# Cross attention in half chunks with gathered exact products, a reordered tail, and parts of the scan moved into the stage before it

## The chip, the cores and the metric

One core of a Trainium2 chip runs the whole program. Its engines run their own instruction streams and meet at semaphores: TensorE (PE, with its weight loads PEld), VectorE (DVE), ScalarE (ACT), GpSimd (POOL), and SyncE (SP), which issues the DMA transfers. The metric is device time in microseconds (us), the median over runs.

## The reference

A block of the Perceiver kind: `x` is 8 x 32 x 512 (256 tokens), the context 8 x 512 x 512. Each step adds to `x` what a sublayer makes of its layer norm:

```
x += cross_attention_0(norm(x), ctx, mask)      # 32 heads of 128, 8 key heads, keys and queries RMS-normed
x += self_attention(norm(x));  x += gated_ffn(norm(x))
x += cross_attention_1(norm(x), ctx)            # keys and values of context and of the latents themselves
x += scan(norm(x))                              # as below
x += octonion_ternary_ffn(norm(x))

# cross attention: q = rms(x Wq), k = rms(kv Wk), v = kv Wv
#   out = softmax(q k^T / sqrt(128) (+ mask)) v, then out @ Wo
# scan: u, gate = split(x W_in);  u = silu(conv4(u) + b)
#   dt, Bm, Cm = rms each of split(u Wx);  delta = softplus(dt Wdt + dt_bias)
#   state = exp(delta A) * state + (delta u) Bm;  y = state . Cm        (32 steps)
#   out = ((y + u D) * silu(gate)) @ W_out
```

The two cross attentions are called L0 and L1 here. Everything is in fp32.

## The kernel before

**Products.** Large products are split: both operands are stored as a high and a low half of type fp32r, and `split_matmul` (lines 67 to 69) makes three matmuls of them (hi hi, hi lo, lo hi). ACT makes the high half by a copy, POOL or DVE the low one by a subtraction. Small products and all turns (transposes by the identity) are done exactly in fp32: `turn_keys`, `turn_probs`, `weigh` (probabilities by values), and the latent scores of L1.

**Cross attention (`stage_context`).** Batch by batch, the 512 context rows come in four chunks of 128. For a chunk, `project_k(0)`, `project_k(1)`, `project_v(0)`, `project_v(1)` each make four of the eight heads: 12 matmuls of 512 columns. Keys go through a chain: ACT squares (line 611), DVE sums (L675), POOL raises to the power -1/2 (L771), DVE scales (`khat`, L683), TensorE turns (L824), ACT copies into `kT`. Beside the chunks of batch b run the eight heads of batch b-1, two per chunk: `scores` (split, with `k_hi`, `k_lo` made for one head at a time), on DVE mask and row maximum (L693), on ACT the exponentials (L625), on DVE normalise, then `turn_probs`, a DVE copy and `weigh`. The order of TensorE within a chunk is written out by hand:

```
scores(h) | project_k(0) | weigh(h-1) | project_k(1) | turn_probs(h) | project_v(0) | turn_keys(0)
scores(h+1) | weigh(h) | project_v(1) | turn_keys(1) | turn_probs(h+1)
```

Every engine runs this through `over_batches`: batches 0 and 1 written out, then a hardware loop of three passes over pairs of batches. The high half of a chunk (`make_hi`, L606) and the low one (`make_lo`, L765) are made a chunk ahead, except for the first chunk of a loop pass, where they are made at its start.

**Tail and out projection.** After the last chunk the eight heads of the last batch are left, one by one (the scores unsplit), with DVE copying and normalising, ACT doing the exponentials and the first eight `wo` weight halves (L970), POOL their low halves. Each batch's outputs go to DRAM. Then a stage of its own, `stage_accumulate` with the class `Accumulate`, loads them back group by group (one head group of four, in 256 KB pieces), splits rows and weights, and makes the 64 products of the two token tiles, 192 matmuls.

**Scan inputs (`stage_scan_inputs`).** Norm, then the product with W_in in eight pairs of 128-channel blocks (weights in four groups; low halves of groups 2 and 3 on POOL, L1483). For the first four pairs ACT copies the product to SBUF (`mi_ux`, L1474), DVE makes the four taps of the convolution from there (L1515, L1518), ACT the silu. The last four give the gate.

**Scan (`stage_scan`).** The product with Wx (L1626, 32 small matmuls), the norm of dt, Bm, Cm (ACT, DVE, POOL, DVE L1780), turns (L1631), ACT copies, store of Bm and Cm to DRAM (L1607) and their loads, broadcast to all partitions. After these in SP's queue come the ternary weights of the last sublayer (`m_gate`, `m_up`) and then w_out, whose high halves ACT makes (L1709). delta and its parts are made pair by pair (biased, three ACT logs, steps with the product `du` on DVE). The scan goes over 8 channel blocks in 4 pieces each: ACT makes dA (L1705), POOL x (L1751, the first two pieces on DVE), DVE scans (L1843, L1837), DVE or POOL multiplies by C (L1850, L1735), TensorE sums (L1647), DVE finishes (L1818, L1823).

The order of the work is set by each engine's instruction order alone, and by the semaphores; there is no planner.

## Time and profile before

| what | value |
|---|---|
| median of 3 runs (lowest, highest) | 1743.61 us (1739.43, 1746.68) |
| the profiled execution, its span | 1745.53 us, 1743.8 us |
| busy share of the span: PE, PEld, DVE, ACT, POOL | 90%, 75%, 54%, 42%, 35% |
| first cross attention: contexts, tail, out projection (us from the start) | 74 to 576, to 606, 612 to 660 |
| second cross attention: the same | 872 to 1407.5, to 1436, 1441.6 to 1488.7 |
| scan inputs, scan | 1491.8 to 1532.8, to 1698.6 |

A window or timeline counts in us from the start of the span; "<-" behind an idle time names the instruction that ended it. "x4" counts instructions that stand in one row because nothing else of that engine comes between. A row of TensorE gives an end that is modelled, so its starts are the surer number. The page's row of granted clock (PEclk) is 9 or 10 tenths over nearly all of the span, and lower behind each tail and in the scan.

### The profile page before, as it was taken

The page shows a single profiled execution, that of the slowest core. Times are in us where ns is not written, and L with a number is a line of the kernel's source. Part 1 is how long each engine was busy: PE and PEld are TensorE (multiplying, and loading weights), DVE is VectorE, ACT ScalarE, POOL GpSimd, SP SyncE. Part 2 cuts the span into 40 slices and gives each one's busy share as a digit, 9 for nine tenths or more (in the row PEclk, how much of TensorE's full clock was granted, in tenths as well). Part 3 has the DMA queues.
Part 4 walks back from the last instruction along what each step waited for, and adds up shares of the span by engine and source line. Part 5 has one row for each costly group of instructions (what it writes and reads, how often), then busy time and mean ns, then how long its engine had stood idle before and what let it go on. Part 6 is the DMA issues. An engine that isn't in the chain of part 4 may idle for free. (4 is left out here: it accounts for less than half of the span.)

```text
span 1743.8 us, 23597 instructions
## 1 busy us (share of the span) xinstructions
PE 1563.4 (90%) x8286; PEld 1309.6 (75%) x8286; DVE 941.4 (54%) x1648; ACT 731.5 (42%) x1419; POOL 604.7 (35%) x578
## 2 busy tenths in 40 slices
PE   7899999999999796698999999999999989755678
PEld 5678888888888575687778888888878877644557
DVE  6625555555555666438524444545444565647972
ACT  6434444444444353337434343434333435335532
POOL 2224443443443300022233334333334330226952
PEclk9999999999999998798999999999999999866798
DMA  8400101100111073419331122031121207341002
GB/s 289 151 31 19 43 19 37 42 28 26 42 36 55 31 235 132 172 38 329 101 103 37 42 52 69 12 80 54 25 69 51 66 25 241 109 196 53 19 7 77
DMA packets 99941, 141.56 MB, mean 81 GB/s; under 512 B 20512, under 2 KB 64704, under 8 KB 95760
## 3 DMA queue, kind: packets, MB, share of 16 engines
q1 hardware_dynamic: 99856, 140.43, 25.2%
q8 instruction: 53, 0.87, 0.2%
q14 instruction: 32, 0.26, 0.0%
HBM read 118.88 MB, written 29.88 MB: 85 GB/s over the span
## 5 line engine op out<-in xcount | busy, mean ns | idle before, releaser
L67 PE MATMUL x_c_kp<-x_w_hi,x_ct_hi 128*128 128x512 f32 x512 | 209.1, 408 | 10.6 <-POOL x_ct_lo L765 7.2
L67 PE MATMUL x_c_vp<-x_w_hi,x_ct_hi 128*128 128x512 f32 x512 | 211.3, 413 | 2.0 <-ACT x_c_vv L620 2.0
L771 POOL TENSOR_TENSOR x_c_krr<-x_c_kms,minus_half 128x4 f32<-128x4 f32 x128 | 128.9, 1007 | 214.6 <-DVE x_c_kms L678 214.6
L69 PE MATMUL x_c_kp<-x_w_hi,x_ct_lo 128*128 128x512 f32 x512 | 201.8, 394 | 0.0
L68 PE MATMUL x_c_kp<-x_w_lo,x_ct_hi 128*128 128x512 f32 x512 | 201.2, 393 | 0.0
L69 PE MATMUL x_c_vp<-x_w_hi,x_ct_lo 128*128 128x512 f32 x512 | 200.5, 392 | 0.0
L68 PE MATMUL x_c_vp<-x_w_lo,x_ct_hi 128*128 128x512 f32 x512 | 200.2, 391 | 0.0
L620 ACT ACTIVATE x_c_vv<-x_c_vp 128x512 f32<-128x512 f32 x128 | 76.6, 599 | 289.8 <-PE x_c_vp L69 289.8
L765 POOL TENSOR_TENSOR x_ct_lo<-x_ct_raw,x_ct_hi 128x512 fp32r<-128x512 f32 x62 | 79.5, 1282 | 288.2 <-ACT x_ct_hi L606 288.2
L611 ACT ACTIVATE x_c_ksq<-x_c_kp 128x512 f32<-128x512 f32 x128 | 76.5, 598 | 201.2 <-PE x_c_kp L69 201.2
L776 POOL TENSOR_TENSOR x_c_k_lo<-x_c_kT,x_c_k_hi 128x512 fp32r<-128x512 f32 x114 | 147.1, 1291 | 0.0
L854 PE MATMUL x_c_op<-x_c_pT,x_c_vv 128*128 128x128 f32 x1024 | 137.3, 277 | 0.9 <-DVE x_ocur L714 0.9
L854 PEld LDWEIGHTS x_c_op<-x_c_pT,x_c_vv 128*128 128x128 f32 x1024 | 130.5, 191 | 8.1 <-DVE x_c_pT L710 1.3
L683 DVE TENSOR_TENSOR x_c_khat<-x_c_kp,x_c_krr 128x512 f32<-128x512 f32 x128 | 88.0, 687 | 88.8 <-POOL x_c_krr L771 88.8
L1647 PE MATMUL sc_yp<-sc_hc,ident 128*128 128x256 f32 x256 | 77.0, 471 | 57.0 <-POOL sc_hc L1735 32.2
L675 DVE TENSOR_REDUCE x_c_kss<-x_c_ksq 128x4 f32<-128x512 f32 x128 | 86.3, 674 | 64.9 <-ACT x_c_ksq L611 64.8
L67 PEld LDWEIGHTS x_c_kp<-x_w_hi,x_ct_hi 128*128 128x128 f32 x512 | 97.2, 190 | 30.7 <-issue 12.7
L1647 PEld LDWEIGHTS sc_yp<-sc_hc,ident 128*128 128x128 f32 x256 | 61.4, 244 | 72.9 <-POOL sc_hc L1735 35.0
L69 PEld LDWEIGHTS x_c_kp<-x_w_hi,x_ct_lo 128*128 128x128 f32 x512 | 96.5, 189 | 21.3
L69 PEld LDWEIGHTS x_c_vp<-x_w_hi,x_ct_lo 128*128 128x128 f32 x512 | 96.1, 188 | 21.8
L67 PEld LDWEIGHTS x_c_vp<-x_w_hi,x_ct_hi 128*128 128x128 f32 x512 | 96.4, 188 | 20.5 <-ACT x_c_vv L620 3.9
L68 PEld LDWEIGHTS x_c_kp<-x_w_lo,x_ct_hi 128*128 128x128 f32 x512 | 97.1, 190 | 18.4
(307 smaller groups left out, 3535.5 us busy)
## 6 DMA issues: line engine op xcount, KB each, us to landing
x_ct_raw<-ctxT SPq DMA_DIRECT2D x64, 256.0 KB, 2.8
x_o_raw<-wo SPq DMA_DIRECT2D x64, 256.0 KB, 6.0
x_q_raw<-wq SPq DMA_DIRECT2D x14, 1024.0 KB, 7.3
x_q_raw<-wkv SPq DMA_DIRECT2D x8, 1024.0 KB, 7.8
q_scratch<-x_ocur SPq DMA_DIRECT2D x32, 256.0 KB, 2.8
x_c_qcur<-q_scratch SPq DMA_DIRECT2D x16, 512.0 KB, 4.3
o_scratch<-x_ocur SPq DMA_DIRECT2D x16, 512.0 KB, 3.0
x_o_oraw<-o_scratch SPq DMA_DIRECT2D x32, 256.0 KB, 3.6
```

The source lines that it names most:

```text
L67: pe.matmul(out, a_hi, b_hi, start=first, stop=False)
L68: pe.matmul(out, a_hi, b_lo, start=False, stop=False)
L69: return pe.matmul(out, a_lo, b_hi, start=False, stop=last)
L611: act.activation(ksq[:], kp[j][:], ACT.Square).then_inc(ksq_done, 1)
L620: act.activation(vv[:, par, t, j * COLS:(j + 1) * COLS], vp[:], ACT.Copy).then_inc(v_done, 1)
L675: dve.tensor_reduce(kss[:, j, :], ksq[:].rearrange("p (g n) -> p g n", g=GRP), AX.X, ALU.add).then_inc(kss_done, 1)
L683: dve.tensor_tensor(khat[:, j, :].rearrange("p (g n) -> p g n", g=GRP), kp[j][:].rearrange("p (g n) -> p g n", g=GRP), krr[:, j, :].unsque ...
L765: pool.tensor_tensor(ct_lo[:, slot], ct_raw[:, slot], ct_hi[:, slot].bitcast(F32), ALU.subtract).then_inc(ct_lo_done, 1)
L771: pool.tensor_tensor(krr[:, j, :], kms[:, j, :], c.minus_half[:, 0:GRP], ALU.pow).then_inc(krr_done, 1)
L776: pool.tensor_tensor(k_lo[:], kT[:, par, j, :], k_hi[:].bitcast(F32), ALU.subtract).then_inc(head_lo_done, 1)
L854: last = pe.matmul(op[:, 0:P], vv[:, par, k, j * HD:(j + 1) * HD], pT[:, slot, k * P:(k + 1) * P], start=k == 0, stop=k == CHUNKS - 1 and ...
L1647: last = pe.matmul(yp[k % 2][:], c.ident[:], hc[:, (PIECES * k + q) % HR, n, :], start=q == n == 0, stop=q == PIECES - 1 and n == PN - 1)
```

## The change

All of the following is one diff.

(a) `stage_context` works in half chunks x = 0, 1. Exact products stand together, the softmax of a head runs one head and its weighing two heads behind its scores:

```
project_k(n,x) | scores(h) | [L1: turn_latents(h-1)] | project_v(n,x) | weigh(h-2) | turn_probs(h-1) | turn_keys(n,x)
```

ACT, POOL and SP run straight code for all 32 chunks instead of the loop (DVE and TensorE keep it); `make_hi` and `make_lo` are always a chunk ahead; the masked scores `sm` have two slots.

(b) The tail: ACT copies the turned probabilities and normalises, makes two weight halves a head, and for the first four heads the high half of the rows of outputs; POOL makes 16 low weight halves. TensorE makes the first 16 products of the out projection (groups 0 to 3, token tile 0) between the heads. The class `OutProjection` replaces `Accumulate` there: outputs come back in four transfers of 1 MB, into the space of `kT` and `vv`, and the weights take four slots in the space of the key weights.

(c) The scan inputs: the first tap is made on ACT from PSUM, taps 1 to 3 on DVE from PSUM; the small loads are in two parts; the product with Wx, its norm, turns and copies and the store of Bm and Cm come into this stage, the product between pairs 5 and 6.

(d) The scan: delta's products lie in other PSUM banks, all biases come first, the logs and steps of later pairs are placed behind the first pieces of dA and of the scan, `du` of pairs 1 to 3 is made on POOL, and DVE makes one early piece of x instead of two. The order of the loads in SP's queue is as it was.

```diff
 # stage_context, TensorE
-                for t in range(CHUNKS):
-                    n, h, j, slot = chunk_no(pair, par, t), head_no(pair, par, t), t * HPC, t % 2
...
+                for t in range(CHUNKS):
+                    n, slot = chunk_no(pair, par, t), t % 2
                     pe.wait_ge(ct_lo_done, n + 1)
+                    for x in range(2):
+                        i = t * HPC + x
+                        h = head_no(pair, par, i)
+                        project_k(n, x, slot)
+                        if valid(h):
+                            scores(h, place(par, i))
+                        if with_latents and valid(h - 1):
+                            turn_latents(h - 1, 1 - x)
+                        project_v(n, x, slot)
+                        if valid(h - 2):
+                            weigh(h - 2, x, place(par, i - 2))
+                        if valid(h - 1):
+                            turn_probs(h - 1, 1 - x)
+                        turn_keys(n, x)
 # stage_context, ACT
+            for n in range(B * CHUNKS):
+                for x in range(2):
+                    h = head_no(0, 0, n * HPC + x)
+                    if n or x:
+                        keys(n - (1 - x), 1 - x)
+                    if x == 0 and n + 1 < B * CHUNKS:
+                        make_hi(n + 1)
+                    square(n, x)
+                    if h + 1 >= 0:
+                        head_hi(h + 1)
+                    if h >= 0:
+                        exps(h)
+                    values(n, x)
...
+            for j in range(KVH):
+                h = last + j
+                last_probs(h - 2)
+                last_normalise(h - 1)
+                for at in range(PER * j, PER * (j + 1)):
+                    proj.weight_hi(act, at)
+                exps(h)
+                if j < EARLY:
+                    proj.rows_hi(act, j, 0)
 # stage_context, DVE
+                        if valid(h - 3):
+                            outputs(h - 3, place(par, i - 3))
+                        if valid(h - 1):
+                            normalise(h - 1, 1 - x)
+                        if valid(h - 2):
+                            probs(h - 2, x)
+                        key_sums(n, x)
+                        if valid(h):
+                            row_max(h, x)
+                        if with_latents and valid(h - 1):
+                            latents(h - 1, 1 - x)
+                        key_scale(n, x)
 # stage_context, TensorE's tail
+                scores(h, (1, j), split=j == 0)
...
+                if j >= LAG:
...
+                    early_products(PER * (j - LAG), 1)
+                turn_probs(h - 1, (j - 1) % 2, True)
+                if j >= LAG:
+                    early_products(PER * (j - LAG) + 1, 1)
+                weigh(h - 2, j % 2, place(0, j - 2), True)
 # stage_out_projection, TensorE
+            for g in range(KVH):
+                for t in range(1 if g < EARLY else 0, TT):
+                    for k in range(DC):
+                        last = proj.product(pe, g, t, k)
 # stage_scan_inputs, ACT and DVE
-                act.activation(ux[:, m % 2], pj[m % 4][:], ACT.Copy).then_inc(ux_done, 1)
+                    last = act.activation(acc[:, m % 2, cols], pj[m % 4][:, cols], ACT.Identity,
+                                          scale=conv_w[:, ch, MK - 1:MK], bias=conv_b[:, ch:ch + 1])
...
-                            x3 = ux[:, b, k * TOK:(k + 1) * TOK].rearrange("p (b t) -> p b t", b=B)
+                        x3 = pj[m % 4][:, k * TOK:(k + 1) * TOK].rearrange("p (b t) -> p b t", b=B)
 # stage_scan_inputs, TensorE
+            for m in range(half_pairs + 2):
+                project(m)
+            pe.wait_ge(u_done, half_pairs)
...
+                    last = pe.matmul(par[:, t * MSP:(t + 1) * MSP], u[:, k, t * P:(t + 1) * P], wx[:, k, :],
+                                     start=k == 0, stop=k == MC - 1)
...
+            for m in range(half_pairs + 2, pairs):
+                project(m)
 # stage_scan, POOL
+                    if k == 1 and q == 0:
+                        inputs(1)
+                    if k >= 2 and k % 2 == 1 and q == 2 and k < MC - 1:
+                        inputs(k // 2 + 1)
 # stage_scan, ACT and DVE
-    EARLY = 2
+    EARLY = 1
+            logs(0)
+            logs(1)
...
+                    if at < 2:
+                        logs(2 + at)
...
+                    if at == 0:
+                        steps(1)
+                        dve.wait_ge(d_done, 2)
+                    if at == 1:
+                        steps(2)
+                        steps(3)
+                        dve.wait_ge(d_done, MC // 2)
```

## Rows read from the trace of the kernel before

**Rows 1.** Windows: length, PE, PEld, DVE, ACT, POOL busy (count), PEclk, DMA share, GB/s

```profile
576.44:605.90 29.46, 21.50 (x127) 14.51 (x125) 22.95 (x50) 11.51 (x26) 10.20 (x8) 1.00 0.05 19
576.44:660.10 83.66, 68.94 (x319) 52.22 (x317) 49.41 (x90) 35.50 (x66) 10.20 (x8) 0.94 0.45 139
1407.50:1488.70 81.20, 72.36 (x362) 57.59 (x360) 46.59 (x91) 35.41 (x66) 10.14 (x8) 0.96 0.45 143
1545.40:1574.80 29.40, 10.77 (x24) 7.67 (x24) 14.39 (x22) 8.96 (x17) 6.94 (x3) 0.56 0.89 352
1574.80:1698.60 123.80, 84.23 (x296) 67.88 (x296) 106.80 (x73) 58.16 (x140) 94.28 (x50) 0.80 0.05 13
```

**Rows 2.** TensorE's timeline in L0: start, length, line, result and operands

```profile
289.64 1.05 PE L854 MATMUL x_c_op<-x_c_pT,x_c_vv 128*128 128x128 f32 x8
...
305.59 1.05 PE L854 MATMUL x_c_op<-x_c_pT,x_c_vv 128*128 128x128 f32 x8
...
317.22 0.60 PE L824 MATMUL x_c_ktp<-ident,x_c_khat 128*128 128x128 f32 x4
317.66 0.60 PE L847 MATMUL x_c_ptp<-ident,x_c_pr 128*128 128x128 f32 x4
318.01 0.48 PE L67 MATMUL x_c_scp<-x_c_k_hi,x_c_q_hi 128*128 128x512 f32 x1
318.33 0.40 PE L68 MATMUL x_c_scp<-x_c_k_lo,x_c_q_hi 128*128 128x512 f32 x1
318.56 0.40 PE L69 MATMUL x_c_scp<-x_c_k_hi,x_c_q_lo 128*128 128x512 f32 x1
320.50 0.49 PE L67 MATMUL x_c_kp<-x_w_hi,x_ct_hi 128*128 128x512 f32 x1 [1.54 <-POOL x_ct_lo L765]
```

**Rows 3.** TensorE's waits in L0, then in L1: sum in us, times, longest

```profile
PE x_c_kp L67 <- POOL x_ct_lo L765: 4.6, 3, 1.5
...
PE x_c_kp L67 <- POOL x_ct_lo L765: 2.6, 2, 1.3
PE x_c_scp L67 <- issue: 2.5, 1, 2.5
```

**Rows 4.** Timeline of TensorE and DVE in the first batch of L0

```profile
103.61 0.39 PE L69 MATMUL x_c_kp<-x_w_hi,x_ct_lo 128*128 128x512 f32 x1
...
115.97 0.39 PE L69 MATMUL x_c_kp<-x_w_hi,x_ct_lo 128*128 128x512 f32 x1
...
106.68 0.69 DVE L683 TENSOR_TENSOR x_c_khat<-x_c_kp,x_c_krr 128x512 f32<-128x512 f32 x1 [1.12 <-POOL x_c_krr L771]
```

**Rows 5.** Groups of ACT and DVE: busy us, mean ns, idle before

```profile
L970 ACT ACTIVATE x_w_hi<-x_o_raw 128x512 fp32r<-128x512 f32 x64 | 40.2, 629 | 32.6 <-DMA x_o_raw<-wo 31.2
L625 ACT ACTIVATE x_c_pr<-x_c_sm,x_c_nmax 128x512 f32<-128x512 f32 x64 | 46.3, 724 | 84.1 <-DVE x_c_nmax L693 84.1
...
L693 DVE TENSOR_REDUCE x_c_nmax<-x_c_sm 128x1 f32<-128x512 f32 x64 | 43.9, 687 | 2.2
```

**Rows 6.** TensorE's timeline at the start of the scan

```profile
1532.90 7.06 PE L1626 MATMUL sc_h<-m_wx,m_u 128*128 128x64 f32 x32 [3.33 <-PEq L1423]
1543.70 0.40 PE L1631 MATMUL sc_h<-ident,mp_n 128*32 128x128 f32 x1 [3.74 <-DVE mp_n L1780]
```

**Rows 7.** Timeline of SP's queue and of ACT in the scan

```profile
1545.17 0.32 SPq L1607 DMA_DIRECT2D bc_scratch<-mp_bcT  x1
...
1574.85 0.63 ACT L1709 ACTIVATE sc_w_hi<-sc_w_raw 128x512 fp32r<-128x512 f32 x1 [16.75 <-DMA sc_w_raw<-wout]
```

**Rows 8.** GpSimd's timeline in the scan inputs and in the scan

```profile
1509.76 4.68 POOL L1483 TENSOR_TENSOR mi_wl<-mi_raw,mi_wh 128x2048 fp32r<-128x2048 f32 x1 [15.44 <-ACT mi_wh L1455]
...
1600.85 2.35 POOL L1751 TENSOR_TENSOR sc_x<-m_du,m_b 128x1024 f32<-128x1024 f32 x1 [1.28 <-DVE sc_hs L1837]
```

**Rows 9.** DVE's timeline in the scan inputs: two runs of six taps

```profile
1508.24 6.84 DVE L1518 SCALAR_TENSOR_TENSOR mi_acc<-mi_ux,m_conv_w,mi_acc 128x248 f32<-128x248 f32 x6
...
1515.76 2.62 DVE L1518 SCALAR_TENSOR_TENSOR mi_acc<-mi_ux,m_conv_w,mi_acc 128x248 f32<-128x248 f32 x6
```

More of the change, by code:

```diff
@@ L471, in stage_context @@
     HPC = KVH // CHUNKS
+    assert HPC == 2
     with ExitStack() as st:
@@ L590, in _ @@
-            if spread:
-                for b in range(B):
-                    run(b // 2, b % 2)
-            else:
-                over_batches(sp, run)
-            for g in range(proj.ahead):
-                proj.load(sp, g)
-            store(B // 2, 0)
-            store(B // 2, 1)
+                if b >= 2:
+                    store(b - 2)
+                load_chunk(b, 3)
+            for g in range(2):
+                proj.load_weights(sp, g)
+            sp.wait_ge(s_ready, last)
@@ L759, in _, with make_lo @@
-            outputs(last + KVH - 1, 1, KVH - 1)
+            for j in range(KVH + 3):
+                h = last + j
+                if j <= KVH:
+                    reciprocal(h - 1, (j - 1) % 2)
+                outputs(h - 3, place(0, j - 3))
+                if j < KVH:
+                    row_max(h, j % 2)
+                if 2 <= j < EARLY + 2:
+                    dve.wait_ge(o_ready, last)
+                    proj.rows_lo(dve, j - 2, 0)
         @block.gpsimd
         def _(pool):
-            def make_lo(n, slot):
+            def make_lo(n):
@@ new lines, in _ @@
+                dve.wait_ge(acc0_done, m + 1)
+                for tap in range(1, MK):
+                    if tap > 1:
+                        dve.wait_ge(conv_done, taps)
+                    for k in range(2):
+                        ch = 2 * m + k
+                        x3 = pj[m % 4][:, k * TOK:(k + 1) * TOK].rearrange("p (b t) -> p b t", b=B)
+                        a3 = acc[:, b, k * TOK:(k + 1) * TOK].rearrange("p (b t) -> p b t", b=B)
+                        last = dve.scalar_tensor_tensor(out=a3[:, :, tap:], in0=x3[:, :, :Q - tap],
+                                                        scalar=conv_w[:, ch, MK - 1 - tap:MK - tap],
+                                                        in1=a3[:, :, tap:], op0=ALU.mult, op1=ALU.add)
+                        end = tap == MK - 1 and k == 1
+                        last.then_inc(acc_done if end else conv_done, 1)
+                        taps += not end
```

900 lines of the change are left out of this document (449 added, 451 removed).

## The prediction

> **What bounds the kernel now.** I read the page's summary first (TensorE busy 90% of the span, no other engine over 54%), then the windows of the stages [rows 1], TensorE's timeline in one chunk of the first cross attention [rows 2], and its waits over both cross attentions [rows 3]. The profiled execution took 1745.53 us (span 1743.8), 1.9 above the median of the runs, 1743.61; I sum against the profiled one and take the sum off the median. What a measurement of this kernel can tell from no change is about 0.5%, 8.7 us.
>
> In a steady chunk TensorE never stops. The same weigh starts 15.95 us apart; a 512-column split matmul starts 0.23 after the one before, a block of four exact turns takes 0.44 before another exact block and 0.35 before a split one, but then the first split matmul takes 0.32 [rows 2]. So 54 split matmuls at 0.2275 to 0.23 (12.3 to 12.4) and 32 exact ones at 0.11 (3.5) make up 15.8 to 15.9 of the 15.95. Only its edges leave time: waits of 4.6 us in three places and 2.6 in two for x_ct_lo, one "issue" of 2.5 [rows 3]. Elsewhere TensorE does not bound: in the first tail it is busy 21.50 of 29.46, after the store of b and c 10.77 of 29.40 beside 352 GB/s of DMA, and in the rest of the scan DVE is busy 106.80 of 123.80 [rows 1].
>
> **Half chunks, steady part.** Exact work and split work stay the same in number; two exact runs per chunk replace five (L0), four replace six (L1). What an edge between the kinds costs: 0.35 + 0.32 stands against 0.44 + 0.23, which is nothing; the slowest reading is 0.32 - 0.23 = 0.09 per run [rows 2]. Three runs x 28 attended chunks x 0 to 0.09 is 0 to 7.5 us in L0, two thirds of it in L1. The whole chunk leaves some 0.035 a run; I take 3 and 2.
>
> Loop edges: ACT and GpSimd make the halves of every chunk one ahead in straight code, so the five waits go. At one such edge the next matmul starts 1.94 after the one before, 1.71 more than usual (318.56 to 320.50 [rows 2]), beside the 1.5 of the wait view; three give 5.0, the L1 pair 2.6 [rows 3]. TensorE itself keeps its loop, so of the 2.5 issue I credit half, 1.3 (bounds 0 and 2.5).
>
> The Trainium skill, "Runtime: NRT & Kernel Launch", section "Instruction fetch mechanics", says that a taken branch out of the fetched pages breaks the sequential prefetch, so an engine stalls at it. By that rule each of the loop's edges would show it on TensorE, and the sum would be some 10 us worse were they all hidden under the x_ct_lo waits today; the trace shows one issue wait only [rows 3], so I keep the half.
>
> **The first batch pays.** With no attention beside it, turn_keys(x) now follows project_v(x) directly. Today the last k matmul starts at 103.61 and khat is done at 106.68 + 0.69 = 107.37: a chain of 3.76 (square, sums, the power, scale). One split matmul and twelve of project_v are 0.23 + 2.73 = 2.96. TensorE will stand 0.8 to 0.85 in each half; a chunk becomes 13.5 instead of 12.35 (103.61 to 115.97) [rows 4], 4 x 1.2 = +4.8, and some 0.4 in the first attended half: +5.2 for each layer (bounds +3 to +7).
>
> In a steady half scores (0.69), weigh and turn (1.3) stand there too: TensorE reaches turn_keys at 2.73 + 0.69 + 2.73 + 0.89 + 0.44 = 7.5 us after the half began, khat should be ready at 2.5 + 3.76 = 6.3, or 6.7 with row_max ahead of key_scale on DVE (each piece 0.69) [rows 4, 5]. Margin 0.8 in L0, about 1.6 in L1, whose half is longer: no stall. Both contexts: L0 -3 -5 +5.2 = -2.8; L1 -2 -2.6 -1.3 +5.2 = -0.7.
>
> **Tail and out projection.** Today 83.66 (L0) and 81.20 (L1) from the last chunk to the end of the product [rows 1]. New: the 16 products of groups 0 to 3 with the first token tile (48 of the 192 matmuls of both tiles, 48 x 0.23 = 11.0) go between the heads, and ACT is now the serial engine: per head two weight_hi, one probability copy, one normalise and, for four heads, a rows_hi at 0.629 each, and exps at 0.724 + 0.19: 5 x 0.63 + 0.91 = 4.06, or 3.43 without rows_hi [rows 5]. TensorE needs 21.50/8 = 2.7 plus two products (6 x 0.23 = 1.38), 4.07. So about 4.06 a head, 32.5, the drain of the last two heads 5.8, the block edge and the first product 2.7: 41. Then 144 matmuls x 0.2275 = 32.8 (192 are 43.7 today), about 1 more at the low clock after the edge: 75, against 83.66: -9 (bounds -5 with 0.5 more a head, -12 at 3.7). In L1 each head also copies pTlat on ACT (about 0.2) and the latent products stay: 4.25 x 8 = 34, +6, +2.7, +32.8, +2.5 = 78: -3 (bounds 0 and -7). Loads of o in larger pieces are issued well ahead and are hidden; if they were not, each of four 1 MB transfers would add its landing, 3.6 us in the page's list for the 256 KB pieces of today.
>
> **Scan inputs.** Projections end today at 1532.90 - 3.33 = 1529.57, then Wx runs alone, 7.06 for 32 matmuls at half clock, and the norm chain makes TensorE wait 3.74 before the turns [rows 6]; b and c are stored at 1545.17 [rows 7]. New: the three DVE taps read PSUM instead of ux, so the six that took 6.84 beside GpSimd's 4.68 should take 2.62 like those later [rows 8, 9]: 4.2 gone (0 if they still collide). So pj(0..5) end two pairs (2 x 2.9 = 5.8) ahead of 1529.57 - 4.2, near 1519.5. Wx goes there: 3.5 at full clock to 7.06 as now. Projects 6 and 7 (5.8) hide sums, power and scale (3.74). Turns and the DVE copy: 1.3. Store at 1519.5 + 3.5 + 5.8 + 1.3 = 1530.1, or 1533.7 with Wx at half clock; I take 1530.7: -14.5 (bounds -10, -15.5). Moved past: SP's store now stands behind the small loads, which are issued tens of us earlier; ACT's tap0 costs twice half of a 512-column pass (0.629) in place of the ux copy, hidden beside 2.9 of TensorE.
>
> The Trainium skill, "SBUF — State Buffer", section "Who interferes with whom", says that a DVE instruction with two SBUF inputs locks out a GpSimd one that reads SBUF, and the reverse, for the whole instruction, while one with a single SBUF input does not contend. The taps' 6.84 against 2.62 agrees [rows 8, 9]. It speaks for the PSUM taps, and against the scan's part of the change below.
>
> **Scan.** From the store to ACT's first w_hi are 29.7 us of DMA (b, c, the ternary weights, then w_raw), 352 GB/s [rows 1, 7]; no transfer is added or dropped, so this stretch moves as it is, and it hides what is rearranged ahead of it (biases, memsets, logs, first steps). After the landing steps(1) and steps(2), (3) run on DVE between scans and logs(2), (3) on ACT: of three 512-column passes of 0.69 on the bound engine a part falls into waits for x, as in the first pieces today: 1.2. GpSimd gets three du products of 1.28 (the page's 512-column subtraction there) beside 94.28 busy of 123.80: three pieces ahead, hidden. GpSimd's x takes 2.35 [rows 8] and reads SBUF: one of the steps caught behind it costs 2.3. Bounds +0 and +7 (three caught); I take +3.5. Scan and inputs: -14.5 + 3.5 = -11.
>
> **Sum.** -2.8 - 0.7 - 9 - 3 - 11 = -26.5: 1745.5 - 26.5 = 1719 profiled, 1743.6 - 26.5 = 1717 in the runs' median. Its own bounds: 1703 (0.09 a run, tails -12 and -7) to 1734.
>
> **Rivals.**
> - *The tail becomes ACT's or stays a chain of waits.* Four engines pass each head on (exps, reciprocal, normalise, turn, copy, weigh). If heads take 4.6 instead of 4.06, eight heads cost 4.3 more in each layer, and if also the scan gives up its +7, the sum is -14: 1730. For it: today TensorE stands 8 of 29.46 in the tail [rows 1]. Against: softmax is now one and two heads behind.
> - *khat late in every half: slower.* Place: DVE between key_sums and key_scale, where row_max waits for scores. If it stands there whole, wait 0.7 and two pieces 1.38, khat comes 2.1 after 6.3 instead of 0.4; at 8.4 it passes TensorE's 7.5 by 0.9. 56 halves of L0 make +50, L1 (margin 1.6) none: 1767. It decides from 26.5/56 = 0.47 a half on. For it: DVE runs outputs, normalise and probs before the sums, each with a wait. Against: row_max runs while GpSimd takes its power (1.1 of DVE idle in the chain [rows 4]).
> - *Gathering better than read.* 0.09 a run (another -4 -3), heads at 3.7, no collision in the scan: 1703.
> - *It doesn't do what it says.* The loop's edges stay with TensorE's own fetch (5.0, 2.6 and 1.3 not gained), no gain from gathering (5), the bc store pulled ahead only 10: 1717 + 18 = 1735, hardly faster.
>
> **How the numbers follow.** Forecast 0.62 (1703 to 1734), tail 0.13 (1724 to 1736), khat 0.08, better 0.09 (1695 to 1706), not what it says 0.08 (1730 to 1740). Range 1699 to 1736: it leaves out khat, a third of better and half of the last, some 0.17. Faster by over 0.5% (below 1734.9): 0.62 + 0.12 + 0.09 + 0.04 = 0.87. Within: 0.01 + 0.04 + 0.02 of khat = 0.07. Slower: 0.06.
>
> **What would show it.** Right: after, no x_ct_lo wait on TensorE; a steady chunk of 15.85 in L0; 13.5 in the first batch with waits on khat; tail and product 75 and 78; bc store 14 us nearer to the last out projection; ACT's wait for w_raw still ending about 30 us after it. Wrong: TensorE waits on khat in attended halves, a chunk over 16; issue waits at each loop edge; DVE taps still at 1.1 each beside GpSimd; scan longer than 123.8 + 7 after the landing.

## The result, and the profile after

The changed kernel takes 1719.03 us, the median of four runs (1713.01 to 1719.69), beside 1741.52 for the kernel before in the same runs: a ratio of 0.986 (95% interval 0.9825 to 0.9898). Measured again on another occasion (the first experiment below) it was 1719.75 beside 1744.07, 0.9868 (0.9847 to 0.9888). So the gain is 1.3 to 1.4%, 22 to 24 us; 1717 was forecast, 26.5 less than before.

The profiled execution of the changed kernel took 1713.01 (span 1711.2), 32.5 less than that of before, which was among the slower of its kernel while this one is the fastest of its own. The stages below are those of the two profiled executions, so their sum is 32.6; what of it belongs to the change and what to the execution is told where it shows.

| stretch | before | after | difference | forecast |
|---|---|---|---|---|
| to the first product of L0's contexts | 74.7 | 74.5 | -0.2 | 0 |
| L0 contexts, to the last turn of keys | 501.65 | 501.53 | -0.1 | -2.8 |
| L0 tail and out projection | 83.4 | 70.25 | -13.2 | -9 |
| self-attention, FFN, L1 queries (code not changed) | 207.2 | 208.5 | +1.3 | 0 |
| L1's last query product and contexts | 540.5 | 540.2 | -0.3 | -0.7 |
| L1 tail and out projection | 81.0 | 73.8 | -7.2 | -3 |
| scan inputs and scan, to the last product | 208.7 | 195.55 | -13.2 | -11 |
| last sublayer, to TensorE's last matmul | 43.0 | 43.2 | +0.2 | 0 |

The page's first part after, to be read beside the 90, 75, 54, 42 and 35% of before:

```profile
PE 1542.8 (90%) x8286; PEld 1301.3 (76%) x8286; DVE 873.5 (51%) x1575; ACT 765.9 (45%) x1468; POOL 633.2 (37%) x598
```

As many matmuls as before, and the share of TensorE is the same: work has moved from DVE to ACT and GpSimd. That view alone tells nothing of where 32 us went. The windows of the stages do (columns as in [rows 1]: tail of L0, tail with out projection of L0, of L1, the window of transfers in the scan, the rest of the scan):

```profile
575.73:610.10 34.37, 31.12 (x179) 23.91 (x178) 17.86 (x38) 27.61 (x56) 21.90 (x16) 1.00 0.51 177
575.73:646.60 70.87, 65.01 (x331) 51.73 (x329) 35.28 (x67) 42.53 (x84) 21.90 (x16) 1.00 0.44 152
1394.70:1469.00 74.30, 69.71 (x376) 57.10 (x374) 30.52 (x59) 43.93 (x93) 21.31 (x16) 1.00 0.42 143
1509.00:1540.00 31.00, 7.44 (x24) 5.40 (x24) 11.42 (x17) 9.87 (x18) 10.60 (x5) 0.58 0.87 333
1540.00:1665.50 125.50, 83.29 (x296) 67.03 (x296) 109.80 (x75) 58.31 (x140) 97.06 (x52) 0.80 0.04 13
```

In the tail TensorE is now busy 31.12 of 34.37 us, against 21.50 of 29.46 [rows 1]: the tail is 5 us longer, and holds 48 matmuls of the out projection, which is shorter by these (11 us). And the clock of tail and out projection is 1.00, where it was 0.94 and 0.96: from the start of the last weigh's last matmul to the start of the next stage's first product it was 6.5 us before (605.47 to 611.97; 5.8 in L1) and is 2.9 now, and in this execution no half clock followed it.

Steady chunks, by two weighs that stand one chunk apart in TensorE's timeline after:

```profile
295.57 1.05 PE L874 MATMUL x_c_op<-x_c_pT,x_vv 128*128 128x128 f32 x8
...
311.50 1.05 PE L874 MATMUL x_c_op<-x_c_pT,x_vv 128*128 128x128 f32 x8
```

15.93, against 15.95 [rows 2]: gathering gave 0.02 us a chunk in L0. In L1 a chunk is 16.96, where it was 17.07. All chunks of L0 with attention beside them but the first are alike now; the three that took 17.77 at the loop's edges are gone. TensorE's waits in L0, then in L1 (`x_o_out` stands there for the product of keys, which now lies in the memory of the out projection's result):

```profile
PE x_c_ktp L837 <- DVE x_c_khat L710: 5.5, 8, 0.7
...
PE x_c_ktp L837 <- DVE x_c_khat L710: 5.7, 8, 0.8
PE x_o_out L67 <- issue: 3.9, 2, 2.0
```

No x_ct_lo any more (4.6 and 2.6 in [rows 3]); in its place eight waits on khat in each layer, all of them in the first batch, and two issue waits in L1 where there was one.

One head of the tail on ACT (start, length, line, result and operands), from one copy of probabilities to the next, and the exponentials of a later head:

```profile
580.22 0.59 ACT L677 ACTIVATE x_c_pT<-x_c_ptp 128x512 f32<-128x512 f32 x1
580.69 0.72 ACT L681 ACTIVATE x_c_pr<-x_c_pr,x_c_rden 128x512 f32<-128x512 f32 x1
581.30 1.15 ACT L1075 ACTIVATE x_w_hi<-x_o_raw 128x512 fp32r<-128x512 f32 x2
582.34 0.72 ACT L645 ACTIVATE x_c_pr<-x_c_sm,x_c_nmax 128x512 f32<-128x512 f32 x1
582.96 0.20 ACT L645 ACTIVATION_READ_ACCUMULATOR x_c_pr<-x_c_sm,x_c_nmax 128x1 f32 x1
583.05 0.62 ACT L1092 ACTIVATE x_o_oh<-x_o_rows 128x512 fp32r<-128x512 f32 x1
583.57 0.59 ACT L677 ACTIVATE x_c_pT<-x_c_ptp 128x512 f32<-128x512 f32 x1
...
592.77 0.72 ACT L645 ACTIVATE x_c_pr<-x_c_sm,x_c_nmax 128x512 f32<-128x512 f32 x1 [0.24 <-DVE x_c_nmax L720]
```

No idle between the first seven: ACT paces the first heads, as forecast, but at 3.35 us a head and not 4.06. Its copies last about 0.6 each and the next operation starts 0.5 behind their start; normalise and exponentials last 0.72, and the next starts 0.61 behind. From the fifth head on ACT waits, and TensorE paces (3.59).

In the scan inputs and at the start of the scan (DVE and POOL, then TensorE, SP's queue and ACT):

```profile
1494.67 2.60 DVE L1631 SCALAR_TENSOR_TENSOR mi_acc<-mi_pj,m_conv_w,mi_acc 128x248 f32<-128x248 f32 x6 [0.84 <-ACT mi_acc L1567]
...
1493.08 4.65 POOL L1602 TENSOR_TENSOR mi_wl<-mi_raw,mi_wh 128x2048 fp32r<-128x2048 f32 x1 [1.10 <-ACT mi_wh L1557]
...
1498.62 3.68 PE L1686 MATMUL mp_par<-m_wx,m_u 128*128 128x64 f32 x32
...
1509.01 0.32 SPq L1547 DMA_DIRECT2D bc_scratch<-mp_bcT  x1
...
1538.43 0.63 ACT L1835 ACTIVATE sc_w_hi<-sc_w_raw 128x512 fp32r<-128x512 f32 x1 [19.34 <-DMA sc_w_raw<-wout]
```

Six taps from PSUM take 2.60 while GpSimd makes a low half right beside them; from SBUF they took 6.84 [rows 9]. TensorE felt that in the kernel before by a detour: ACT's silu waited 4.99 for the taps, the next high half of the weights stood behind it on ACT, GpSimd's low half behind that, and TensorE's projections waited for this low half:

```profile
1523.55 0.39 PE L67 MATMUL mi_pj<-mi_xT_hi,mi_wh 128*128 128x256 f32 x1 [3.04 <-POOL mi_wl L1483]
```

The changed kernel has no such wait. Wx takes 3.68 instead of 7.06 [rows 6]. The store of Bm and Cm comes 40.2 us after the last out-projection product (1468.81) instead of 56.8, and the first w_hi 29.42 after the store instead of 29.68 [rows 7]. Behind it (DVE, POOL):

```profile
1540.67 2.30 DVE L1948 TENSOR_TENSOR_SCAN sc_h<-sc_dA,sc_x 128x1024 f32<-128x1024 f32 x1 [18.30 <-ACT sc_dA L1829]
1542.88 3.42 DVE L1903 SCALAR_TENSOR_TENSOR m_delta<-m_delta,sc_hc 128x512 f32<-128x512 f32 x2
...
1543.05 2.70 POOL L1880 TENSOR_TENSOR sc_x<-m_du,m_b 128x1024 f32<-128x1024 f32 x1 [13.51 <-DVE sc_h L1948]
```

The two steps take 3.42 (0.67 for the first, 2.83 for the second, which starts while GpSimd makes its x), and the stretch from the first w_hi to the last product grew from 122.26 to 125.93.

### The profile page after: what moved, and what is told of

Its sections match the earlier page's. It is cut to its first block and busy times, and to the rows that moved or that the text cites. A ratio compares the mean times of both kernels' runs of the same rounds, so it can differ in the third digit from the quotient of the medians.

```text
span 1711.2 us, 23192 instructions
## 1 busy us (share of the span) xinstructions
PE 1542.8 (90%) x8286; PEld 1301.3 (76%) x8286; DVE 873.5 (51%) x1575; ACT 765.9 (45%) x1468; POOL 633.2 (37%) x598
## 5 line engine op out<-in xcount | busy, mean ns | idle before, releaser
L67 PE MATMUL x_o_out<-x_w_hi,x_ct_hi 128*128 128x512 f32 x512 | 213.1, 416 | 7.3 <-issue 3.9
L69 PE MATMUL x_o_out<-x_w_hi,x_ct_lo 128*128 128x512 f32 x512 | 202.3, 395 | 0.0
L68 PE MATMUL x_o_out<-x_w_lo,x_ct_hi 128*128 128x512 f32 x512 | 201.2, 393 | 0.0
L626 ACT ACTIVATE x_c_ksq<-x_o_out 128x512 f32<-128x512 f32 x128 | 76.8, 600 | 253.6 <-PE x_o_out L69 253.6
L799 POOL TENSOR_TENSOR x_c_k_lo<-x_kT,x_c_k_hi 128x512 fp32r<-128x512 f32 x114 | 146.9, 1288 | 0.0
L874 PEld LDWEIGHTS x_c_op<-x_c_pT,x_vv 128*128 128x128 f32 x1024 | 133.4, 191 | 9.6
L874 PE MATMUL x_c_op<-x_c_pT,x_vv 128*128 128x128 f32 x1024 | 134.6, 274 | 0.0
L67 PEld LDWEIGHTS x_o_out<-x_w_hi,x_ct_hi 128*128 128x128 f32 x512 | 97.0, 190 | 24.4 <-issue 8.3
L69 PEld LDWEIGHTS x_o_out<-x_w_hi,x_ct_lo 128*128 128x128 f32 x512 | 96.9, 189 | 22.0
L68 PEld LDWEIGHTS x_c_vp<-x_w_lo,x_ct_hi 128*128 128x128 f32 x512 | 96.5, 188 | 20.4
L67 PEld LDWEIGHTS x_c_vp<-x_w_hi,x_ct_hi 128*128 128x128 f32 x512 | 96.5, 188 | 19.5
```

Of the source, the lines that this page charges most:

```text
L67: pe.matmul(out, a_hi, b_hi, start=first, stop=False)
L68: pe.matmul(out, a_hi, b_lo, start=False, stop=False)
L69: return pe.matmul(out, a_lo, b_hi, start=False, stop=last)
L626: act.activation(ksq[:], kp[x][:], ACT.Square).then_inc(ksq_done, 1)
L799: pool.tensor_tensor(k_lo[:], kT[:, b % 2, j, :], k_hi[:].bitcast(F32), ALU.subtract).then_inc(head_lo_done, 1)
L874: end = pe.matmul(op[:, 0:P], vv[:, par, k, j * HD:(j + 1) * HD], pT[:, slot, k * P:(k + 1) * P], start=k == 0, stop=k == CHUNKS - 1 and n ...
```

## The experiments

All are edits of the changed kernel, whose own 1719.4 (the mean of its two medians) is what they are held against; the ratios are to the kernel before.

**The same kernel again.**

> The changed kernel once more, beside the kernel before, to see how large the gain is: the two profiled executions differ by 32.5 us, the medians of the runs by 22.5. If the executions scatter and the gain is what the medians say, the ratio stays near 0.986 (1717 to 1720 against 1741); if the profiled difference is the true one, the ratio comes nearer 0.981. In the trace each stage should repeat within 1 us, but for the issue waits of TensorE in the second cross attention (2 of them, 3.9 us), which could differ from execution to execution.

1719.75. The traces repeat the stages: scan inputs and scan 195.4, L1 tail 73.8. Three things differ, each by more than the 1 us expected. L1's loop edges cost 5.81 and 2.33 (3.73 and 2.20, 5.9 in all, in the first execution): at the dearer one TensorE is idle for 2.75 us, and the rest is half clock behind it (0.52 from 1121 to 1128 us). The unchanged middle took 210.0 (206 to 212 over all executions here, 207.2 in the one of the kernel before). And the clock after L0's tail fell this time, behind the same gap of 2.9 us (the window 609 to 620 us of the first and of the second execution; the third number from the end is PEclk):

```profile
609.00:620.00 11.00, 8.39 (x41) 6.96 (x40) 5.42 (x10) 4.91 (x9) 0.00 (x0) 1.00 0.79 275
```

```profile
609.00:620.00 11.00, 8.66 (x31) 7.03 (x32) 5.81 (x11) 6.19 (x12) 0.00 (x0) 0.84 0.76 248
```

1.00 and 0.84, 1.6 us on the out projection. Neither is an exception: this kernel and the edits below that leave the tail as it is have eight traces in all, and with the same gap of 2.9 us the clock fell behind L0's tail in five of them and behind L1's in two. So a single trace of this kernel is good to some 6 us, and the medians are the gain. The profiled 32.5 holds some luck.

**The first batch: turn_keys a half later.**

```diff
                         project_k(n, x, slot)
+                        if pending:
+                            turn_keys(*pending.pop())
...
-                        turn_keys(n, x)
+                        if valid(h):
+                            turn_keys(n, x)
+                        else:
+                            pending.append((n, x))
```

> In the first batch, which has no attention beside it, turn_keys of a half is put behind the next half's project_k instead of directly behind its own project_v. Theory (the chain from the last k matmul to khat, 3.76 us, is what TensorE waits for there): the eight waits on khat per layer go, a chunk of the first batch takes 12.3 instead of 13.7, 5.4 us per layer, 10.8 us in all against the changed kernel. Rival (the stall only moves, to the slot of kp or to the first head's scores, which wait for the halves of its keys): chunk 12.3, but a wait of some 4 us at the first attended half, and the time falls by less than 3 us.

1704.97, a ratio of 0.9786 (0.9759 to 0.9812): 14.4 less by the medians, more than the 10.8 expected. In the traces it is 6.6 less in each layer's contexts, once L1's loop edges are set aside. The turns of the first batch, after and then in this kernel, two halves apart each:

```profile
90.32 0.66 PE L837 MATMUL x_c_ktp<-ident,x_c_khat 128*128 128x128 f32 x4 [0.71 <-DVE x_c_khat L710]
...
104.02 0.66 PE L837 MATMUL x_c_ktp<-ident,x_c_khat 128*128 128x128 f32 x4 [0.71 <-DVE x_c_khat L710]
```

```profile
85.78 0.60 PE L837 MATMUL x_c_ktp<-ident,x_c_khat 128*128 128x128 f32 x4
...
97.59 0.60 PE L837 MATMUL x_c_ktp<-ident,x_c_khat 128*128 128x128 f32 x4
```

13.70 becomes 11.81, below even the 12.35 of the kernel before, where TensorE waited 0.25 in each of these chunks for another thing, ACT's copy of the values (`x_c_vv`). The chain to khat is what TensorE waited for; nothing took its place but one wait for khat at the start of the attended halves (1.1 in L0, 0.8 in L1).

**TensorE in straight code.**

```diff
-            over_batches(pe, run)
+            for b in range(B):
+                run(b // 2, b % 2)
```

> TensorE's order in both cross attentions is written out as straight code for all batches instead of two batches and a loop of three passes. Theory (the issue waits at the loop's edges in the second cross attention are TensorE fetching the loop's start again): the chunks of 20.69 and 19.16 there become 16.96 like the rest, 5.9 us less, nothing in the first cross attention. Rival (these waits come with any code of this length, or the longer program costs its own fetches): as many issue waits as before at other places, within 2 us of the changed kernel.

1711.36, 0.9816 (0.9795 to 0.9837): 8 less. All chunks of L1 with attention beside them but the first are 16.96, and its waits are these (the second row is of the tail, which the window includes):

```profile
PE x_c_ktp L837 <- DVE x_c_khat L710: 5.7, 8, 0.8
PE x_c_vp L862 <- ACT x_c_pr L681: 2.0, 3, 1.0
PE x_o_out L67 <- PEq L242: 1.7, 1, 1.7
```

No issue wait is left, so they were the loop's; by what in the loop they come about no run separates. In other executions one of the two edges stands in this view as a wait for POOL's x_ct_lo (the 2.75 of the second execution of the changed kernel), though that half was made a chunk ahead; it too is gone here. A releaser in this view is inferred, and an issue wait can bear the name of the last semaphore.

**Exact products apart.**

```diff
-                        project_v(n, x, slot)
+                        project_v(n, x, slot, 0)      # two of its four parts
                         if valid(h - 2):
                             weigh(h - 2, x, place(par, i - 2))
+                        project_v(n, x, slot, 1)      # the third
                         if valid(h - 1):
                             turn_probs(h - 1, 1 - x)
+                        project_v(n, x, slot, 2)      # the fourth
                         turn_keys(n, x)
```

> The exact products are taken apart again: weigh, turn_probs and turn_keys stand in project_v after two, three and four of its four parts, so a chunk has six exact runs in the first cross attention instead of two, with everything else as in the changed kernel. Theory (an edge between exact and split products costs nothing that shows; gathering saved 0.02 us a chunk): chunk 15.93 to 15.97, time of the contexts within 1 us. Rival (an edge costs 0.035 to 0.09, as the prediction took it): chunk 16.07 to 16.3, 4 to 10 us more in each layer.

One run, 1747.89. Two weighs a chunk apart in L0:

```profile
304.46 1.06 PE L877 MATMUL x_c_op<-x_c_pT,x_vv 128*128 128x128 f32 x8
...
320.50 1.06 PE L877 MATMUL x_c_op<-x_c_pT,x_vv 128*128 128x128 f32 x8
```

16.04 against 15.93, 0.11 for four more runs of exact products: 0.028 a run, between the two theories and near the 0.035 of the prediction. Yet five runs in the old order had cost 15.95 and not 16.01, so it is not the number of runs alone that sets a chunk; I leave that open. In L1 a chunk went from 16.96 to some 17.87, which is most of the 28 us:

```profile
PE x_c_op L877 <- DVE x_c_pTlat L738: 11.5, 54, 0.6
```

TensorE waits for pTlat, DVE's copy of the turned latents, in 54 of 56 halves, because the weigh now stands only half a project_v behind the turn of the latents (11.5 us of idle; by the starts of the matmuls some 0.36 a half, 20 us). So what this edit loses in L1 is mostly the distance to DVE's copy and not the gathering. The kernel before shows no wait for pTlat, so this doesn't explain the 0.11 by which its chunk of L1 was longer; that stays open too.

**Early products behind the heads.**

```diff
-                if j >= LAG:
...
-                    early_products(PER * (j - LAG), 1)
                 turn_probs(h - 1, (j - 1) % 2, True)
-                if j >= LAG:
-                    early_products(PER * (j - LAG) + 1, 1)
...
             weigh(last + KVH - 1, (KVH - 1) % 2, (1, KVH - 1), True)
+            early_products(0, PER * KVH)
```

> In both tails TensorE makes the 16 early products behind the last weigh instead of between the heads; ACT, GpSimd and DVE do what they did. Theory (the heads are paced by ACT, 3.35 us each in the trace of the changed kernel while rows_hi are made, and TensorE fills its gaps with products): heads go at 3.35 or a little less, the last weigh comes 3 to 5 us earlier, then 16 x 0.69 = 11 us of products follow, part of which covers the 3.66 us gap at the block edge: 4 to 8 us more in each layer, 8 to 15 in all. Rival (TensorE paces the tail, the products only change places): no more than 2 us either way.

1724.48, 0.9894 (0.9877 to 0.9911): 5.1 more by the medians, under the 8 to 15 expected; in the traced stretches of the two layers 5.6 and 3.4, 9.0 in all, its low end. The last weigh comes 4.5 us sooner (30.3 behind the last turn of keys instead of 34.9), then:

```profile
605.45 0.48 PE L67 MATMUL x_o_out<-x_w_hi,x_o_oh 128*128 128x512 f32 x1
...
618.40 0.47 PE L67 MATMUL x_o_out<-x_w_hi,x_o_oh 128*128 128x512 f32 x1 [1.78 <-DVE x_o_ol L1090]
```

11 us of products and a gap of 2.2. So of the 11 us per layer that the products put between the heads, half was free in L0 and a third in L1; the rest lengthens the heads of the later part, where TensorE paces. L0's tail and product take 75.85 here, so 7.6 of their 13.2 are gained without the early products.

**Logs and steps ahead of the landing.**

```diff
-                    if at < 2:
-                        logs(2 + at)
+                    if at == 0:
+                        logs(2)
+                        logs(3)
...
                     if at == 0:
                         steps(1)
-                        dve.wait_ge(d_done, 2)
-                    if at == 1:
                         steps(2)
                         steps(3)
```

> In the scan, logs(2) and logs(3) both follow the first dA on ACT, and steps(1) to steps(3) all follow the first scan on DVE, that is before ACT's wait for w_out's first part (19.34 us in the changed kernel). Theory (steps(2) and (3), 1.7 us each beside GpSimd's x, lie on DVE's path behind the landing and make up the 3.67 us by which the stretch from the first w_hi to the last product grew): 3.4 us less. Rival (DVE has to wait there for GpSimd's x or for dA anyway): within 1 us.

1715.92, 0.9841 (0.9821 to 0.986): 3.5 less by the medians, though the intervals overlap; the trace is the surer ground. The second scan and the third:

```profile
1546.38 2.30 DVE L1949 TENSOR_TENSOR_SCAN sc_h<-sc_dA,sc_x 128x1024 f32<-128x1024 f32 x1 [12.22 <-ACT sc_dA L1829]
...
1550.14 2.30 DVE L1949 TENSOR_TENSOR_SCAN sc_h<-sc_dA,sc_x 128x1024 f32<-128x1024 f32 x1
```

The third starts 3.76 behind the second (7.02 before this edit), and the stretch from the first w_hi to the last product is 123.26 instead of 125.93. So the steps were 2.7 of the 3.67 by which that stretch had grown; what the last 1.0 is stays open.

**w_hi one block later.** `weight_hi(k)` is the wait and the copy of the lines taken out, for block k.

```diff
-                    if q == 0:
-                        act.wait_ge(w_in[k % 2], 16 * (k // 2 + 1))
-                        act.activation(w_hi[:, k, :], w_raw[:, k % 2], ACT.Copy).then_inc(w_hi_done, 1)
+                    if k and q == 2:
+                        weight_hi(k - 1)
...
+            weight_hi(MC - 1)
             make_hi(MC - 2)
```

> ACT makes w_hi of channel block k-1 behind the third dA of block k (the last one behind all dA) instead of w_hi of block k behind its first dA; nothing else is changed. Theory (DVE stands 18.3 us before the second scan only because ACT waits there for w_out, which is last in the queue behind the ternary weights; b and c have landed long before): the second scan starts some 15 to 18 us sooner, the end of the scan too, 14 to 17 us less. Rival (the scan's other inputs have not landed either, or a later wait for w_out takes the place of this one): DVE waits for b or c, or ACT for w_raw at block 1, and the gain stays under 5 us.

1701.74, 0.9764 (0.9743 to 0.9785): 17.7 less. DVE's first two scans:

```profile
1522.46 2.30 DVE L1952 TENSOR_TENSOR_SCAN sc_h<-sc_dA,sc_x 128x1024 f32<-128x1024 f32 x1
...
1527.83 2.30 DVE L1952 TENSOR_TENSOR_SCAN sc_h<-sc_dA,sc_x 128x1024 f32<-128x1024 f32 x1
```

They stand 5.4 apart instead of 23.3. The scan never needed the ternary weights or w_out there; one instruction of ACT that did stood ahead of dA(1). Store to last product went from 155.35 to 137.39. This stall was in the kernel before too (16.75 [rows 7]), and the prediction took it over: "this stretch moves as it is".

**Wx behind the last projections.**

```diff
-            for m in range(half_pairs + 2):
+            for m in range(pairs):
                 project(m)
             pe.wait_ge(u_done, half_pairs)
...
-            for m in range(half_pairs + 2, pairs):
-                project(m)
             pe.wait_ge(n2_done, 1)
```

On ACT the last two gates stand ahead of the square of the norm, to match.

> In the scan inputs the Wx product follows pairs 6 and 7 again (with its norm behind it), all else as in the changed kernel: taps from PSUM, first tap on ACT, turns and store in this stage. Theory (the store of Bm and Cm sets the start of the window of transfers, and the window's 29.4 us move with it): the norm chain of 3.7 us stands bare and the Wx product may fall into a lower clock, the store comes 3.5 to 6 us later relative to the stage's start, and so do the first w_hi and the end. Rival (the window's end is set by the ternary weights and w_out, not by the store): the store comes later, the first w_hi does not, within 1 us.

1721.28, 0.9879 (0.9859 to 0.9898). By the medians 1.9 more, within the scatter; in the trace, from the stage's first product (1484.50):

```profile
1517.98 0.33 SPq L1547 DMA_DIRECT2D bc_scratch<-mp_bcT  x1
```

```profile
1547.53 0.63 ACT L1833 ACTIVATE sc_w_hi<-sc_w_raw 128x512 fp32r<-128x512 f32 x1 [16.43 <-DMA sc_w_raw<-wout]
```

Store at 33.5 instead of 29.3 (+4.2), w_hi at 63.0 instead of 58.7 (+4.3), last product +3.75. The window of transfers does move with the store. Wx took 3.68 here as well, directly behind the projections, so its place in the order alone does not bring the low clock; in the kernel before a gap of 3.33 stood ahead of it [rows 6].

**Halves of token tile 1 at the end of the tail.**

```diff
             last_probs(last + KVH - 1)
+            for g in range(EARLY):
+                proj.rows_hi(act, g, 1)
 # DVE, behind its loop over heads
+            for g in range(EARLY):
+                proj.rows_lo(dve, g, 1)
```

The same lines go out of the next stage.

> ACT and DVE make the halves of the outputs of groups 0 to 3, token tile 1, at the end of the tail's stage instead of at the start of the next one. Theory (of the 3.66 to 3.9 us in which TensorE stands between the last early product and the first product of the new stage, all but a block edge of 1.0 to 1.3 is the wait for these halves, 2.6 us on DVE in the trace): 2.5 us less in each layer, 5 in all against the changed kernel. Rival (the outputs' rows have not landed by then, or ACT's four copies push the last head): nothing gained, or up to 2 us more.

1718.28, 0.9848 (0.9814 to 0.9881): no gain. From the last weigh to the last product it is 2.2 us more in each layer than in the first execution of the changed kernel, and in L0 0.6 more than in the executions whose clock fell there. DVE's end of the tail, then TensorE:

```profile
610.18 0.29 DVE L748 COPY x_ocur<-x_c_op 128x128 f32<-128x128 f32 x1 [1.99 <-PE x_c_op L878]
610.39 2.48 DVE L1101 TENSOR_TENSOR x_o_ol<-x_o_rows,x_o_oh 128x512 fp32r<-128x512 f32 x4
```

```profile
613.35 0.47 PE L67 MATMUL x_o_out<-x_w_hi,x_o_oh 128*128 128x512 f32 x1 [3.21 <-PEq L478]
...
615.18 0.63 PE L67 MATMUL x_o_out<-x_w_hi,x_o_oh 128*128 128x512 f32 x1
```

The edit put them in the wrong place: the low halves stand behind the last copy of outputs on DVE, which waits for the last weigh, so the stage itself ends 2.5 later and TensorE waits for its own sequencer. The gap is 3.5 (the expectation counts from the last weigh's first matmul, which is 0.8 to 1 longer), and matmuls 0.63 long (starts 0.43 apart, 1.2 GHz) follow it until 617.8.

**All together.** The edits of the second, third, sixth, seventh and ninth kernel.

> All of these together: turn_keys of the first batch a half later, TensorE in straight code, logs and steps ahead of the landing, w_hi a block later, and the halves at the end of the tail. If the gains measured one by one (14.5, 8, 3.5, 17.7) and the 5 expected of the last one lie at different places and add up: 1719.5 - 48 = 1671, with steps partly inside what w_hi gives: 1671 to 1675. If they overlap or straight code of TensorE runs into later fetches: 1680 or more.

1683.24, 0.9648 (0.9623 to 0.9673): 36 less than the changed kernel, not the 44 to 48 expected. The ninth edit's loss is in it (37.6 from last weigh to last product in both layers), and in the scan a collision (DVE, POOL):

```profile
1503.23 7.25 DVE L1915 SCALAR_TENSOR_TENSOR m_delta<-m_delta,sc_hc 128x512 f32<-128x512 f32 x3
```

```profile
1502.08 7.85 POOL L1892 TENSOR_TENSOR sc_x<-m_du,m_b 128x1024 f32<-128x1024 f32 x3 [13.06 <-DMA m_b<-bc_scratch]
```

Three steps, 0.68 each when alone, take 2.4 each on average, in turns with three x of GpSimd (2.6). While DVE waited for w_out anyway this cost nothing; now it delays the second scan to 19.2 behind the store (13.7 with w_hi alone). So once w_hi is out of the way, the sixth edit, a gain by itself, shows none any more: from the store to the last product it is 138.92 with both and 137.39 with the seventh alone (traces with the changed kernel's own scan lie within 1.0 of each other there).

**All together, mended.**

```diff
+                if j == KVH + 2:                      # ahead of the last copy of outputs
+                    for g in range(EARLY):
+                        proj.rows_lo(dve, g, 1)
 # scan: all logs ahead of the first dA, all steps ahead of DVE's piece of x
```

> As the combination before, with two places mended that its trace showed. First, in the tail DVE makes the low halves of token tile 1 ahead of its last copy of outputs and not behind it: the stage then ends some 1.7 us sooner, TensorE's gap at the block edge falls from 4.3 to about 2.1 us, and if the low clock that followed that gap goes with it, some 2.9 us less in each layer, 5.8 in all. Second, all logs precede the first dA on ACT, and all steps precede the first piece of x on DVE: the three steps that took 7.25 us in turns with GpSimd's x (three of 2.6 each) should take 0.7 each with no x beside them, and the second scan starts 3.4 us sooner after the store. Together 1683.2 - 9 = 1674. Rival (the steps meet GpSimd's x again, or the first scan waits for the logs as long as the steps did): 1680 or more.

1680.73, 0.9632 (0.9606 to 0.9658): the lowest median here, 64 us under the kernel before and 39 under the changed one, though its interval overlaps that of the first combination. The tail's part did what it should (last weigh to last product 34.4 in L0 and 34.15 in L1, in both together 6.7 less than in the combination before it and 2.2 less than in the first execution of the changed kernel):

```profile
603.45 2.49 DVE L1109 TENSOR_TENSOR x_o_ol<-x_o_rows,x_o_oh 128x512 fp32r<-128x512 f32 x4
605.86 0.28 DVE L748 COPY x_ocur<-x_c_op 128x128 f32<-128x128 f32 x1
```

The scan's part did not: the second scan starts 19.5 behind the store. The collision only moved on, to the last step and DVE's own piece of x (alone 0.69 and 1.23):

```profile
1503.15 1.89 DVE L1913 SCALAR_TENSOR_TENSOR m_delta<-m_delta,sc_hc 128x512 f32<-128x512 f32 x1 [1.15 <-ACT sc_hc L1819]
1504.96 3.36 DVE L1923 TENSOR_TENSOR sc_x<-m_du,m_b 128x1024 f32<-128x1024 f32 x1
```

The traced executions of the two combinations don't show the 2.5 us of the medians: this one is 2.7 longer. Against the 6.7 of the tails stand 3.1 in the unchanged middle (211.7 against 208.5), 3.2 in scan inputs and scan (the store comes 1.2 later, and from it to the last product it is 140.99 against 138.92), and 2.9 at other places. The scan's part of this edit is thus a loss as far as one trace shows.

## Why the prediction was right, and where its steps were not

The time, the sign and the range held, and most of the mechanisms with them; but the sum came out near the measured one partly by luck, because errors cancelled. In the traced executions the contexts gained 3.1 less than forecast, the tails with their products 8.4 more, scan inputs and scan 2.2 more; of the 32.6 so traced the medians keep 22 to 24. The second execution of the changed kernel was 3.0 longer than the first (loop edges 2.2, the clock behind L0's tail 1.6 and the unchanged middle 1.5 more, the start and L0's first chunks 2.5 less); where the rest lies no run shows.

- *No stall on khat in attended halves.* Right: no such wait in any attended half, so the slower rival did not happen. khat is done 1.06 us before its turn in a steady half of L0 and 1.65 to 1.73 before it in L1, where 0.8 and about 1.6 were forecast.
- *The first batch pays 5.2 a layer.* Right: +5.7 in L0, from the first product to the end of the first attended chunk. Taking it back gained 14.4 by the medians, 6.6 a layer in the traces: more than the 5.7, since 11.81 is under the chunk of the kernel before.
- *The x_ct_lo waits go.* Right in L0 (3 x 1.82). In L1 the two waits for x_ct_lo went (2.9 by the starts), but the step "I credit half, 1.3" of the issue wait failed: TensorE's edges cost 5.9 and 8.1 in two executions, against 4.3 (one chunk of 21.37 beside 17.07) before. Straight code gained 8 us. That agrees in L1 with what the Trainium skill says in "Runtime: NRT & Kernel Launch", section "Instruction fetch mechanics", of a stall at a taken branch, though no run shows the fetch itself. In L0 no edge shows a stall, with the same kind of loop; why is open.
- *Gathering, 3 and 2.* 0.02 x 28 = 0.6 in L0, 0.11 x 28 = 3.1 in L1. Small, and not by a price for each run: in L0 three runs fewer gave 0.02 a chunk, while four more in the fourth experiment cost 0.11.
- *Tail, -9 and -3.* The mis-sized term is "5 x 0.63 + 0.91 = 4.06": I added lengths, where ACT starts the next operation 0.1 us before the last one ends. Two weight_hi take 1.15, four 2.20. It came to 3.35 a head. TensorE's own 4.07 a head, made of busy time, was too high as well: where it paces, it needs 3.59. The second is the clock: of the kernel before, the 192 matmuls took 47.8 from the first start to the last, not 43.7, and some 2.9 of that is low clock behind the gap of 6.5 (14 starts 0.43 apart, the level of 1.2 GHz, to 617.8); I wrote "about 1 more" for the new edge, where the gap of 2.9 is followed by a low clock in some executions (1.6) and by none in others.
- *Store 14.5 sooner.* 16.6. The taps gave what was said: 2.60 beside GpSimd, and TensorE's wait of 3.0 for the low half behind them is gone. No run takes the taps back to SBUF, so this part rests on the traces. What the Trainium skill, "SBUF — State Buffer", section "Who interferes with whom", says of a DVE instruction with two SBUF inputs agrees with 6.84 against 2.60, and with 7.25 for three steps of 0.68. Of the rest of the 16.6, the place of Wx is worth 4.2 (eighth experiment); its clock and the block edge that stood ahead of it (7.06 to 3.68, and a gap of 3.33) make the remainder with the taps. For one SBUF input the prediction left out the exception that the Trainium skill makes in the same section, "outside the 2-port perf modes". A row of the kernel before goes against the rule as the prediction has it: two first taps, whose one tensor input lies in SBUF, took 4.57 beside GpSimd's low half, where two others took 0.73 (in which mode they ran no run shows):

```profile
1519.40 4.57 DVE L1515 TENSOR_SCALAR mi_acc<-mi_ux,m_conv_w,m_conv_b 128x256 f32<-128x256 f32 x2 [1.03 <-ACT mi_ux L1474]
```

- *The window moves as it is, then +3.5.* 29.68 and 29.42, then +3.67. Right, and the steps were most of it (2.7). What the prediction did not ask is whether the window had to be waited for at all: 17.7 us lay there, three quarters of what the whole change gained.

## What to carry to other kernels

Where a row says that an engine waited 17 us for a transfer, ask what stands behind that instruction in its queue and whether it needs the transfer: moving one copy was worth three quarters of what a change of 1100 lines had gained. Price a serial engine by the distance of its starts in a run of operations, not by the length of one. When a pipeline is reordered for its steady state, look at its first pass apart: without the work that hides a chain there, the same order can stall on it. And measure an edit again when another one has taken away the wait that hid its cost.

## What the runs showed of the hardware that was not expected

- ACT's copies of 512 columns, 0.58 to 0.63 long, start 0.5 us apart back to back.
- The same gap of TensorE behind a tail (2.9 us between starts, behind 34 us of work) was followed by 2.4 GHz in some executions and by 1.2 GHz for a few us in others; gaps of 1.9 (eleventh experiment) and 2.2 (fifth) there by 2.4 GHz, gaps of 3.5, 5.8 and 6.5 by 1.2 GHz. At L1's loop edges starts 2.2 apart were followed by either: by 1.2 GHz in the first execution of the changed kernel (at 1119.93), by 2.4 GHz in the fifth experiment.
- Steps of 0.68 on DVE with two inputs in SBUF took 1.75, 2.83 and 2.82 in turns with GpSimd's x (2.35 alone); taps with one input in PSUM took 0.43 each beside GpSimd's low half, and from SBUF 0.44 with GpSimd idle.
- Executions of one kernel differ by up to 6 us at fixed places: the loop's edges of TensorE, the clock after a tail, the unchanged stages after it (206 to 212 us).
